# TensorE's two programs in the other order, and the low halves of the value weights on GpSimd

**Profile.** The page is one execution under the profiler, slowest core; times in us unless marked ns, Lnnn a source line. Parts: engine busy times, 40 slices in busy tenths (PEclk is TensorE's granted clock), DMA queues, the critical chain, the costliest instruction groups (busy, mean ns, idle before and its releaser), DMA issues.

```text
span 2210.2 us, 58290 instructions
## 1 busy us (share of the span) xinstructions
PE 2123.5 (96%) x18891; PEld 1958.4 (89%) x18891; DVE 1476.9 (67%) x4957; ACT 1432.2 (65%) x2982; POOL 714.3 (32%) x989
## 2 busy tenths in 40 slices
PE   7899999999999999999999999999999999999965
PEld 6698998989999999999999999999999999999855
DVE  6576767767666667666666766666666766666641
ACT  5364666666676666666666667666667676667643
POOL 3141433424233323333333333333333333332233
PEclk9999999999999999999999999999999999999976
DMA  3140403214000000000000000000000000000000
GB/s 110 40 134 21 140 24 105 75 56 121 6 6 8 8 8 8 8 8 8 8 8 8 8 8 8 8 8 8 8 8 8 8 8 7 6 8 8 4 4 5
DMA packets 54291, 57.76 MB, mean 26 GB/s; under 512 B 5872, under 2 KB 51664, under 8 KB 54096
## 3 DMA queue, kind: packets, MB, share of 16 engines
q1 hardware_dynamic: 44880, 43.26, 6.7%
q10 hardware_dynamic: 9216, 12.59, 1.9%
HBM read 51.63 MB, written 4.19 MB: 25 GB/s over the span
## 4 chain that ended last, share of the span: by engine, by line
PE 87%; issue 5%; DVE 4%; ACT 2%; POOL 1%; DMA 0%; ACTq 0%; POOLq 0%; SPq 0%; PEld 0%; DVEq 0%; PEldq 0%
PE OO L615 20%; PE S L576 8%; PE S L585 6%; PE F L814 5%; PE F L817 5%; PE M L671 4%; PE Y L560 4%; PE Y L522 3%; PE Y L524 3%; PE Y L523 3%; PE S L522 3%; PE S L523 2%; PE S L524 2%; PE OO L522 2%; PE OO L524 2%
## 5 line engine op out<-in xcount | busy, mean ns | idle before, releaser
L615 PE MATMUL OO<-V,Ex 128*128 128x129 f32 x4096 | 525.5, 278 | 8.1 <-issue 5.8
L615 PEld LDWEIGHTS OO<-V,Ex 128*128 128x128 f32 x4096 | 488.5, 193 | 12.2 <-issue 8.6
L1011 ACT ACTIVATE Ex<-S 128x512 f32<-128x512 f32 x512 | 297.5, 594 | 202.8 <-PE S L585 199.6
L1324 DVE SCALAR_TENSOR_TENSOR acc<-OO,rden,acc 128x128 f32<-128x128 f32 x960 | 281.7, 344 | 9.4 <-DVE rden L1313 0.3
L1307 DVE TENSOR_REDUCE negm<-Y 128x2 bf16<-128x512 f32 x256 | 176.7, 690 | 162.6 <-PE G L560 157.0
L411 POOL TENSOR_TENSOR a2l<-FF,a2h 128x512 fp32r<-128x512 f32 x128 | 163.3, 1287 | 323.4 <-ACT a2h L1168 267.5
L1301 DVE TENSOR_TENSOR yl<-Y,yh 128x512 fp32r<-128x512 f32 x256 | 175.5, 686 | 119.3 <-ACT yh L998 119.0
L998 ACT ACTIVATE yh<-Y 128x512 fp32r<-128x512 f32 x256 | 153.1, 598 | 74.4 <-PE Y L524 49.7
L411 POOL TENSOR_TENSOR a1l<-wgu_in,a1h 128x384 fp32r<-128x384 f32 x128 | 129.3, 1011 | 183.1 <-ACT a1h L1023 183.1
L585 PE MATMUL S<-ident_bf,negm 128*128 128x128 bf16 x2048 | 184.8, 221 | 0.0
L1307 DVE TENSOR_REDUCE negm<-G 128x2 bf16<-128x512 f32 x256 | 174.5, 681 | 0.1
(11 more groups left out here) (269 smaller groups left out, 6008.6 us busy)
## 6 DMA issues: line engine op xcount, KB each, us to landing
wgu_in<-in_wgu SPq DMA_DIRECT2D x128, 192.0 KB, 2.3
wd_in<-in_wd ACTq DMA_DIRECT2D x64, 192.0 KB, 2.5
xT_in<-in_xT SPq DMA_DIRECT2D x32, 128.0 KB, 2.0
x_res<-in_x SPq DMA_DIRECT2D x32, 128.0 KB, 2.1
out<-yout SPq DMA_DIRECT2D x32, 128.0 KB, 1.8
stage_in<-in_h SPq DMA_DIRECT2D x8, 256.0 KB, 3.1
FF<-in_qk SPq DMA_DIRECT2D x4, 256.0 KB, 4.8
stage_in<-in_vo SPq DMA_DIRECT2D x4, 256.0 KB, 6.4
```

The lines of the kernel that those rows point to most:

```text
L615: ins = mm(O[j][:, tc * T:tc * T + D + 1], Ex[:, p % 2, j, c:c + P], V[:, uc, h, :], start=(uc == 0), stop=(uc == TC - 1))
L1011: act_do(Ex[:, p % 2, j, :], S[j][:], ACT.Exp, scale=SCALE).then_inc(ex_sb.sem, 1)
L1324: v.scalar_tensor_tensor(out=acc[:, tc, :], in0=O[j][:, tc * T:tc * T + D], scalar=rden[:, j, tc:tc + 1], in1=(x_res if h == 0 else acc)[: ...
```

**Old kernel.**

| what | value |
|---|---|
| median of 3 runs | 2211.32 us (2204.53 to 2216.03) |
| profiled execution, its own time | 2211.96 us |
| span of its trace | 2210.2 us |
| TensorE busy | 2123.5 us (96%) |
| VectorE busy | 1476.9 us (67%) |
| ScalarE busy | 1432.2 us (65%) |
| GpSimd busy | 714.3 us (32%) |
| chain that ended last | TensorE 87%, issue 5%, VectorE 4% |

**Task.**

```python
def _L0_attn_ref(x, Q, K, VO):      # 16 heads, rank 64
    xq = jnp.einsum('btd,hrd->bthr', x, Q)
    xk = jnp.einsum('bud,hrd->buhr', x, K)
    scores = jnp.einsum('bthr,buhr->bthu', xq, xk) / sqrt(dim)
    attn = jax.nn.softmax(scores, axis=3)
    return jnp.einsum('bthu,bud,hde->bte', attn, x, VO)

# _L0_ffn_ref: 64 experts of 96 hidden columns, the best 8 of a token, 64 places in each, and a shared expert
# _L1_attn_ref: linear attention with elu + 1, 16 heads of 8

def _L1_ffn_ref(x, w1_w, w1_s, w2_w, w2_s, h1_w, h1_s, h2_w, h2_s, w3_w, w3_s):
    def _tlin(x, w, s):              # weights -1, 0, 1 (times 8 here)
        return jnp.einsum('bsi,oi->bso', x, w) * s
    h = jax.nn.silu(_tlin(x, w1_w, w1_s)) * _tlin(x, w2_w, w2_s)
    h = jax.nn.gelu(_tlin(h, h1_w, h1_s), approximate=False)
    h = jax.nn.gelu(_tlin(h, h2_w, h2_s), approximate=False)
    return _tlin(h, w3_w, w3_s)

x = _layernorm(x + _L0_attn_ref(x, ...), axis=-1)
x = _layernorm(x + _L0_ffn_ref(x, ...), axis=-1)
x = _layernorm(x + _L1_attn_ref(x, ...), axis=-1)
x = _layernorm(x + _L1_ffn_ref(x, ...), axis=-1)
```

**Modification.** The condition is turned round, so that the program without low products stands directly behind the test and the other one behind it. The four subtractions that make `VOl` move from VectorE's program to the head of GpSimd's, ahead of those for the other weights; VectorE keeps the copies that make `VOh`.

```diff
@@ gpsimd
+            for n in range(4):
+                w = slice(n * PIECE, (n + 1) * PIECE)
+                pool.wait_ge(vo_hi.sem, n + 1)
+                nc.gpsimd.tensor_tensor(VOl[:, w], stage_in[:, n, :], VOh[:, w].bitcast(F32), ALU.subtract)\
+                    .then_inc(vo_split.sem, 1)
             for n, (name, c, w) in enumerate(PIECES):
@@ tensor
             low_on = pe.value_load(low_flag[0:1, 0:1], min_val=0, max_val=1)
-            with pe.If(low_on > 0):
+            with pe.If(low_on < 1):
+                pipeline(pe, iteration, NB)
+            with pe.Else():
                 pipeline(pe, lambda a, b, c, d, more: iteration(a, b, c, d, more, True), NB)
-            with pe.Else():
-                pipeline(pe, iteration, NB)
@@ vector
-            vo_hi = sig("vo_hi")
             for n in range(4):
...
                 v.tensor_copy(VOh[:, w], stage_in[:, n, :]).then_inc(vo_hi.sem, 1)
-                dve.wait_ge(vo_hi.sem, n + 1)
-                v.tensor_tensor(VOl[:, w], stage_in[:, n, :], VOh[:, w].bitcast(F32), ALU.subtract)\
-                    .then_inc(vo_split.sem, 1)
```

More of the change, by code:

```diff
@@ L282, in build @@
         split_ld = [sig(f"split_ld{i}") for i in range(4)]
-        vo_split = sig("vo_split")
+        vo_hi, vo_split = sig("vo_hi"), sig("vo_split")
         qkh_sb, qkl_sb = sig("qkh_sb"), sig("qkl_sb")
```

**Outcome.** Change in run time: +2.6%.

The changed kernel took 2287.11 us in the median of 6 runs (2261.08 to 2297.03), against 2212.28 us for the kernel before, measured beside it. The ratio is 1.0262, with a 95% interval from 1.0236 to 1.0289. The profiled execution took 2296.69 us, with a span of 2294.9 us against 2210.2. The ratio leaves out the three executions near 2296 us; with all six the medians are 3.4% apart, and the experiments show where such a spread comes from.

A forecast was written before the change was run, and what follows sets the result against it. The prediction took TensorE, busy for 96% of most of the span, to bound the kernel. Branch 3, clock 0.5 and start 0.5 us sum to 4 us, from 2211.3 to 2207 us, range 2198 to 2214.

The forecast's parts named there:

- The change takes no product from the steady loop; it acts in places passed once.: TensorE's steady loop: claimed to keep all its products, with effects only in places passed once; no time counted for it.
- The rival named: Branch gives nothing, its gap being the flag's reading; the end jump doesn't hide, costing 4 us: 2215 us; no separate chance.
- The branch: Between TensorE's two programs: of 4.9 us from flag to first product, removing the jump to distant code gives about 3 us.
- 0.5 us of clock: First sixteen products behind the branch gap: a shorter idle may save part of 1.4 us, likely 0.5.
- The start: Value weights' low halves at the kernel's start: made on GpSimd, the last ends 0.9 us sooner; 0.5 us counted as gained.
- The end: TensorE's jump over the unused program after its last product: up to 4.9 us just hides before the store, costing nothing.
- The sum: Whole kernel: 3 + 0.5 + 0.5 = 4 us gained, from the median of 2211.3 to 2207 us.

**Why the prediction was wrong.**

The prediction was 2207 us, 4 us faster, with 5% for a change to the slower side by over 0.5%; measured was 2287 us, ratio 1.0262 (1.0236 to 1.0289).

**Main cause.** Exchanging TensorE's two programs moved the executed loop of 1582 instructions by 30 instructions against the edges of the 16 KB blocks, of 256 instructions each, in which TensorE's code is fetched. In the kernel before, the loop began at an edge and lay in 7 blocks. In the changed kernel it reaches into an eighth, whose edge it passes 15 instructions before its branch back, and in 8 of 27 passes of the profiled execution the code of the whole pass was fetched anew, nine packets of 16 KB each time. Such a pass took 67.0 us and not 56.9. With the programs in the old order and 226 never executed instructions that put the loop on the same place against the edges as in the changed kernel, the time was 2284.3 us against 2210.8. With the whole change and 30 idle instructions ahead of the branch that put the loop back, it was 2208.8 us.

**"The change takes no product from the steady loop; it acts in places passed once."** This is the step that failed: the steady loop stood in the sum at nothing. The argument counted products and didn't ask where their code lies. Each of the loop's slow passes cost some 10 us. The trace before held a hint: 38 packets for TensorE's code and a loop that ran from 580 to 2060 us without one, so its code was held, and whether it fits could depend on its place. The rival named, 2215 us through a jump at the end, wasn't the one that came.

**How the pass gets lost.** In a slow pass of the changed kernel a first packet comes as the loop's last block is entered (679.9 us), 1.2 us later the one for the loop's start, and TensorE stands 3.7 us. My reading is that the block asked for beyond the loop takes the place of the loop's first: 7 blocks and the one asked for beyond them fit, 8 and one don't. The nine packets of a slow pass are as many as the loop's eight blocks and that one. The replacement itself isn't seen in a trace, and of the places that leave the loop in 7 blocks only the one at an edge was run.

The Trainium skill's page "Runtime: NRT & Kernel Launch", in its section on instruction fetch mechanics, gives TensorE 128 KiB for code, refilled in 16 KiB blocks, which makes eight. The packets of 16 KB and the step from 7 to 8 blocks agree. The same section says that a taken branch to code outside the current window of two pages forces a fetch and a stall. The trace has such stalls, 3.7 us at the loop's start and 2.9 us at the jump over the experts' code. The window doesn't come out as two pages here: in the kernel before, TensorE branched back over the loop's seven blocks 26 times without a packet or a stall, and the measurement decides.

That the request sometimes gets away before the branch back and sometimes doesn't is an inference from three placements of the loop: with the last edge 1, 15 and 36 instructions before the loop's end there were 1, 4 to 8, and 23 slow passes, and the medians were 2226.7, 2284 to 2294 and 2500.7 us. What decides it from pass to pass is open; no run here shows it.

**The branch: some 3 us, and 0.5 us of clock.** The branch was right and a little small; the clock isn't shown. From the flag to the first product it took 1.25 us in the whole change with the loop put back, against 4.9, so 3.6 us were won. The trace's record of the branch instruction settles what the gap was: 3.82 us before, and 0.09 us with the new order. From the flag to that instruction it took 0.9 us, less than the 1.5 to 2.5 estimated for reading and testing it. The first sixteen products took 2.02 us against 3.43, at a granted clock of 1.00 against 0.58, which would be another 1.4 us. But they took 3.44 us in the changed kernel and 3.23 with the order alone changed, with the same idle of 2.1 us ahead of them. So the shorter gap doesn't bring this gain by itself, and what does is open.

**The start: 0.5 us gained by GpSimd.** Wrong in size and sign, without weight. The 1.25 us taken for a subtraction came from a stretch with VectorE idle (and four of them from 10.2 us would end at 15.2, not 15.4). Beside VectorE's work a subtraction took 1.65 us, and VectorE's copy, for whose end the next subtraction waits, took 1.49 us and not 0.4. That the engines may stretch each other was said, but counted far too small: with only the subtractions moved, the last quarter's products began 1.0 us later and not 0.9 us sooner. This part alone left the time where it was, ratio 1.0004 (0.9991 to 1.0018).

**The end: a jump of 4.9 us just hides.** Right. In the whole change with the loop put back, the last branch took 3.8 us and ended at 2196.9 us, and the store was issued at 2197.4; in the changed kernel it took 3.3 us and ended 1.0 us ahead of the store. From the store to the end of the span it was 3.0 us with the loop put back, against 2.2 before, so at most 0.8 us showed.

**The sum.** 4 us were forecast for what the change was seen to do. With the loop back in its place the ratio was 0.9985 (0.9971 to 0.9999), which is 2 us between the medians and 0.2 to 6.4 us by the interval. The forecast of 4 lies inside, partly by luck, as the start went the other way. The miss is the term that wasn't in the sum: in the profiled execution, eight passes at 10.1 us make 81 of the 84.7 us by which its span grew.

**What to carry to other kernels.**

A long loop on TensorE had a place as well as a length here. When anything ahead of such a loop in its own program changes, even code that is never run, compare the instruction packets of the page before and after. Here a count that grew by nine for each slow pass (38 to 110), together with "issue" waits at the loop's start, meant that the loop's code was being fetched again. The remedy was thirty idle instructions ahead of the loop, where the engine waits anyway, and with them the changed kernel took 2208.8 us and not 2287.1.

**What the runs showed that was not expected.**

- Instructions that never ran changed the time by up to 12%: 247 of them 2500.7 us, 226 of them 2284.3, 212 of them 2226.7, none 2210.8 to 2212.4.
- A fetched pass cost a few stalls (3.7 us at the start, 2.9 us at the jump, and 0.3 to 1.8 us where the second block is entered), and the slower clock behind them added a third: of 10.1 us, 3.5 were longer products at a mean granted clock of 0.95 over the pass.
- The kernel before had its loop begin exactly at a block's edge. That was the last place on the good side: one instruction earlier and the loop would touch an eighth block. By count alone 211 of the 256 places against the edges leave this loop in 7 blocks and 45 don't, so the change was unlucky to land on one of the 45; of the 211 no other was run.
